# ScalarE's order of a step: a block's turned rows copied ahead of the first corners

### What is the reference?

```python
def _bilinear_sample(xb, py, px):
    ...
    corners = [(y0, x0, (1.0 - ay) * (1.0 - ax)), (y0, x0 + 1.0, (1.0 - ay) * ax), (y0 + 1.0, x0, ay * (1.0 - ax)), (y0 + 1.0, x0 + 1.0, ay * ax)]
    for yc, xc, wgt in corners:
        ...
        out = out + g * (wgt * valid.astype(xb.dtype))[None]
    return out

def _deform_forward(x, weight, bias, p_weight, p_bias):
    pout = _conv2d(x, p_weight, p_bias)
    o1, o2, m = jnp.split(pout, 3, axis=1)
    ...
    sampled = jax.vmap(_bilinear_sample)(x, py, px)
    sampled = sampled * mask[:, None]
    out = jnp.einsum('bckhw,ock->bohw', sampled, w) + bias[None, :, None, None]

def _moe(tokens, router_w, w1, b1, w2, b2):
    ...                                  # top 2 of 8 experts, shares in `combine`
    for e in range(E):
        h = jax.nn.gelu(tokens @ w1[e] + b1[e], approximate=False)
        y = h @ w2[e] + b2[e]
        out = out + combine[:, e:e + 1] * y

x = x + _L0_conv_ref(_ln_c(x), ...)
t = _to_tokens(x)
t = t + _L0_ffn_ref(_ln_t(t), ...)
```

### What does the change do?

In ScalarE's list `take_block(b)` (the copy of the block's turned rows to `zinT`), with `first_weights` for block 0 alone, moves from behind the first corners, the tanh of the routing shares and the mask's tanh to directly behind `keep_pair(j)`. The next block's weights, `w1e`, stay where they were. No instruction is added or taken away, and the other engines' lists are the same.

```diff
                 for j in range(PAIRS):
                     if on["B"]:
                         keep_pair(j)
+                    if (b := block_at(i, j, BEGUN)) is not None:
+                        if b == 0:
+                            first_weights(b)
+                        take_block(b)
+                    if on["B"]:
                         if PAIRS * g + j + LEAD < PAIRS * groups:
                             first_corner(PAIRS * g + j + LEAD)
                     if j == 16 and on["M"]:
...
                     if j == 9 and on["P"]:
                         squash_mask(p)
-                    if (b := block_at(i, j, BEGUN)) is not None:
-                        if b == 0:
-                            first_weights(b)
-                        take_block(b)
-                        if not is_late(b):
-                            next_weights(b)
+                    if (b := block_at(i, j, BEGUN)) is not None and not is_late(b):
+                        next_weights(b)
                     if (b := block_at(i, j, HIDDEN)) is not None:
                         hidden_block(b)
```

### Where does the old version spend its time?

One profiled execution on the slowest core, in us unless ns is written; L12 is line 12 of the kernel. 1 busy time (PEld: TensorE's weight loads), 2 busy tenths in 40 slices (PEclk: granted clock), 3 DMA queues, 4 the chain that ended last, 5 costly groups with the idle time before them and its releaser, 6 DMA issues.

```text
span 2776.1 us, 52938 instructions
## 1 busy us (share of the span) xinstructions
PE 2497.0 (90%) x14164; PEld 2048.4 (74%) x14164; DVE 2132.3 (77%) x6795; ACT 1483.5 (53%) x3547; POOL 1946.6 (70%) x1842
## 2 busy tenths in 40 slices
PE   5688878999899999999999999999899999998896
PEld 3467666787788877787788877788777877877663
DVE  4689887889788887888788888888687777785332
ACT  3444445565556655555556555565455555554452
POOL 2488876777777776777777777777777777774642
PEclk8899999999999999999999999999999999999996
DMA  5989888999999998999999999999999999984653
GB/s 171 353 316 353 324 322 309 339 346 332 347 326 348 355 340 322 343 337 329 337 349 339 359 337 337 344 331 333 321 311 332 321 330 336 348 312 162 189 172 99
DMA packets 344283, 868.09 MB, mean 313 GB/s; under 512 B 45868, under 2 KB 162740, under 8 KB 343864
## 3 DMA queue, kind: packets, MB, share of 16 engines
q0 software_dynamic: 193664, 684.44, 68.3%
q1 hardware_dynamic: 150328, 180.28, 19.2%
HBM read 723.90 MB, written 140.65 MB: 311 GB/s over the span
## 4 chain that ended last, share of the span: by engine, by line
PE 61%; DVE 11%; DMA 8%; issue 7%; POOL 7%; ACT 4%; SPq 1%; ACTq 0%; DVEq 0%; POOLq 0%
PE ps_conv L1216 22%; PE ps_f L1236 8%; PE ps_y L1259 8%; DVE samp L910 6%; DMA patch<-patch_table,idx_ring 6%; PE ps_t L1192 6%; PE ps_m L1149 5%; POOL patch L594 4%; PE ps_n L1331 2%; PE ps_f L1227 2%; ACT samp L684 2%; PE ps_n L1294 1%; POOL z_rows L547 1%; DMA zin<-z_rows 1%; PE ps_n L1328 1%
## 5 line engine op out<-in xcount | busy, mean ns | idle before, releaser
L910 DVE SCALAR_TENSOR_TENSOR samp<-patch,w_ring,samp 128x256 f32<-128x256 f32 x3456 | 1498.4, 476 | 303.6 <-ACT samp L684 300.9
L594 POOL DMA_INDIRECT patch<-patch_table,idx_ring x1152 | 1253.5, 1088 | 466.3 <-issue 267.7
L1216 PE MATMUL ps_conv<-convw,sampT 128*128 128x256 f32 x4608 | 1119.3, 384 | 27.3 <-ACT sampT L691 27.2
L1216 PEld LDWEIGHTS ps_conv<-convw,sampT 128*128 128x128 f32 x4608 | 838.8, 193 | 124.3 <-ACT sampT L691 32.9
L684 ACT ACTIVATE samp<-patch,w_ring 128x256 f32<-128x256 f32 x1152 | 538.1, 512 | 193.0 <-DMA patch<-patch_table,idx_ring 187.7
L691 ACT COPY sampT<-ps_t 128x512 f32<-128x512 f32 x576 | 338.5, 588 | 362.0 <-PE ps_t L1192 360.0
L1236 PE MATMUL ps_f<-zinT,w1e 128*128 128x128 f32 x2384 | 334.4, 284 | 70.1 <-ACT zinT L719 68.4
L1236 PEld LDWEIGHTS ps_f<-zinT,w1e 128*128 128x128 f32 x2384 | 300.0, 193 | 125.1 <-ACT zinT L719 120.3
L1259 PE MATMUL ps_y<-w2s,hT 128*128 x1304 | 345.5, 388 | 48.2 <-DVE yout L944 47.5
L1192 PE MATMUL ps_t<-ident,samp 128*128 128x128 f32 x2304 | 355.7, 278 | 32.4 <-DVE samp L910 32.3
L568 POOL DMA_INDIRECT ygot<-y_rows,yslot x256 | 269.2, 1052 | 155.4 <-issue 69.2
(11 more groups left out here) (152 smaller groups left out, 1983.2 us busy)
## 6 DMA issues: line engine op xcount, KB each, us to landing
zin<-z_rows SPq DMA_DIRECT2D x326, 136.0 KB
y_rows<-yout SPq DMA_DIRECT2D x326, 128.0 KB
patch_table<-xt SPq DMA_DIRECT2D x96, 256.0 KB, 6.7
patch<-patch_table,idx_ring POOLq DMA_INDIRECT x1152, 6.7
xb<-xg SPq DMA_DIRECT2D x32, 512.0 KB, 6.8
out<-shared SPq DMA_DIRECT2D x32, 512.0 KB, 5.1
shared<-xg SPq DMA_DIRECT2D x24, 512.0 KB, 6.7
patch<-xg SPq DMA_DIRECT2D x8, 512.0 KB, 5.1
```

What stands on the lines that cost most here:

```text
L594: nc.gpsimd.indirect_dma_start(patch[:, n % GRING], None, table, bass.IndirectOffsetOnAxis(idx_ring[:, g % RING, s:s + 1], 0)).then_inc(s_ ...
L910: ins = nc.vector.scalar_tensor_tensor(samp[:, n % SRING], src, w_ring[:, g % RING, c, s:s + 1], samp[:, n % SRING], ALU.mult, ALU.add)
L1216: ins = nc.tensor.matmul(dst, sampT[:, j % TRING, h, cc], convw[:, k, cc], start=False, stop=(k == TAPS - 1 and cc == CC - 1), skip_group_ ...
```

### How long did it take before?

| | before |
|---|---|
| time, median of 3 runs | 2769.07 us (2768.53 to 2775.81) |
| profiled execution, its own time | 2777.97 us |
| its span | 2776.1 us |
| TensorE (PE) busy | 2497.0 us, 90% |
| VectorE (DVE) busy | 2132.3 us, 77% |
| GpSimd (POOL) busy | 1946.6 us, 70% |
| ScalarE (ACT) busy | 1483.5 us, 53% |
| HBM traffic | 311 GB/s over the span |
| chain that ended last, shares by engine | PE 61%, DVE 11%, DMA 8%, issue 7%, POOL 7%, ACT 4% |

### What was predicted before the run?

It took TensorE to bound the kernel, busy 289.47 of 300 us, with GpSimd close behind. Of TensorE's 68.4 us wait 40% was kept, 27 us: 2769 - 27 = 2742 us, range 2712 to 2770.

### Did it help?

The edit saved 1.7% of the run time.

| | before | after |
|---|---|---|
| time, median | 2772.44 us (4 runs) | 2727.18 us (4 runs, 2721.81 to 2732.69) |
| ratio | | 0.9833, 95% interval 0.9807 to 0.9859 |
| profiled execution, its span | 2776.1 us | 2727.1 us |
| TensorE busy | 2497.0 us | 2476.8 us |
| TensorE idle, the span less its busy time | 279.1 us | 250.3 us |

The kernel became 45 us faster.

A forecast was written before the change was run, and what follows sets the result against it.

The forecast's parts named there:

- What bounds the kernel: Steady stretch: TensorE bounds the kernel where the change acts, busy 289.47 of 300 us, with GpSimd close behind.
- The wait for the block's rows goes: TensorE before the hidden product: nearly all of its 68.4 us idle time, in 46 waits, can go from there.
- A late gather as the source of the long waits, not the corner's own time: ScalarE's copy to `zinT`: corners' 0.91 us can't make waits averaging 1.5 us, longest 4.7; a late gather can.
- 40% kept: Whole kernel: of TensorE's 68.4 us wait, 40% stays gained, 68.4 x 0.4 = 27 us.
- The place of the loss: VectorE's blends: a late gather still holds them, and TensorE running ahead meets it one or two pairs later.
- almost no time left: GpSimd, steady stretch: some 298 of 300 us taken by work and issue, so it can hardly issue gathers sooner.
- Later corners would cost: VectorE's wait for corners, already 300.9 us: corners come 0.36 us later in 326 block steps, 117 us in all.
- The rival: Slower kernel, about 2789 us, if a sixth of 117 us reaches TensorE and GpSimd eats the gain; slower: 0.09.

### Why the prediction had the direction and sized the gain too low

The main cause: in a block's step ScalarE made two first corners, and waited for their gathers, ahead of a copy that TensorE needed at once; the change takes both off the hidden product's path. TensorE's idle time before that product fell from 68.4 to 20.7 us, its weight loads' wait from 120.3 to 29.4 us, and the span by 49 us (2776.1 to 2727.1 us). The cause had two parts of about equal worth. With the gathers' waits alone put back ahead of the copy the kernel took 2750 us (ratio 0.9910, against 0.9843 of the change): 0.67% or 18 us by ratios. With two other small copies ahead of it, which hold it up by 0.61 us, the kernel took 2768 us, with the same copies behind it 2746 us: 0.68% or 19 us. The two add to 37 of some 43 us (1.57%), with an uncertainty of some 10 us on the first and 7 us on the second by estimate from the intervals of the ratios. The corners had held the copy up by 0.81 us and not 0.61, so in proportion their part would be some 25 us, an estimate; the runs don't tell the rest apart.

Point by point:

- **What bounds the kernel: right.** TensorE was busy 289.47 of 300 us in a steady stretch, and relieving it shortened the span. That the 47.7 us taken from its waits at the hidden product nearly equal the 49 us of the span comes of two effects that cancel, as the fourth point shows.
- **The wait for the block's rows goes: right in place, a little high in size.** "Nearly all of the 68.4 us can go": 47.7 us went. Of the 20.7 us left, 15.6 us are in the first steps of groups. They can't go by this order, since ScalarE still copies the turned pair (0.59 us) and then the rows (0.38 us), and TensorE has nothing else to do meanwhile; in 15 of these steps it was idle 0.73 us.
- **A late gather as the source of the long waits, not the corner's own time: half of the cause.** For the longest waits it holds: put back alone, the gathers' waits made waits of up to 5.3 us, and own time alone none above 2.2 us. But the prediction argued from a mean of 1.5 us and a longest wait of 4.7 us that own time couldn't make such waits, and in 15 first steps of groups TensorE was idle exactly 1.52 us with no gather late: ScalarE's copy of the pair, then 0.81 us of corners, then the copy of the rows. With the new order in first steps alone the kernel took 2760 us, a gain of 13 us. Own time was worth about as much as the gathers: the 19 waits with a late gather ahead made 36.4 of the 68.4 us, the 27 others 32.0 us.
- **40% kept: the step that failed.** The prediction took 68.4 x 0.4 = 27 us; 45 us came, two thirds of the 68.4 us. Three things were wrong in it.
  - The term left out: the sum counted only TensorE's idle time and took its busy time as fixed. The whole idle time fell from 279.1 to 250.3 us, by 28.8 us, which is 42% of the 68.4 (34.3 us or 50% in a second trace of the changed kernel). But the busy time fell too, by 20.2 us (15.8 us in the second trace), and 15.3 us of that are the hidden product's own 2384 matmuls, 334.4 to 319.1 us. A weight load that comes late behind matmuls in flight costs no idle time, but the busy time goes with the number of such loads: the kernel before had 139 of them, the changed one 5. With the new order in first steps alone there were still 139, and the hidden product took 332.6 us. Counted without its overlap with the matmuls before it, the hidden product's busy time fell by 23.6 us, and no other group of TensorE's instructions changed by more than 4 us. That late loads are what lengthened it is read from this order of the kernels, not tested by itself.
  - The place of the loss: it was to be VectorE's blends, met one or two pairs later. TensorE's wait for them before it turns a pair went from 32.3 to 29.3 us. The loss was at the result product, which waited 13.2 us for ScalarE's Gelus (0 before) and 56.8 us for VectorE's last step of an older block (47.5 before): 22.5 us more, against the 47.7 us less at the hidden product (14.8 against 45.1 us in the second trace).
  - The reason given for 40%: that GpSimd had "almost no time left", 298 of 300 us. In that stretch it is nearly so. Its waits there, in the kernel before (us in total, times, longest us):

```profile
POOL patch L594 <- issue: 31.9, 107, 0.3
POOL patch L594 <- DVE samp L910: 13.0, 26, 3.2
POOL z_rows L547 <- issue: 9.1, 30, 0.3
POOL ygot L568 <- issue: 8.8, 29, 0.3
```

  About 0.30 us stands before each of its 207 indirect DMAs, also before those whose wait the view puts down to VectorE, and before none of its 16 small operations; so it was taken up for 231.34 + 62 = 293 of 300 us, with 5.6 us to spare. But one full stretch isn't the kernel. From 500 to 2500 us the same view has this line:

```profile
POOL patch L594 <- DVE samp L910: 131.9, 175, 4.2
```

  Less 0.30 us of issue in each of the 175 waits (52 us) this leaves 79 us in 2000, or 4%, in which GpSimd waited for VectorE to free a patch: more than the 1.6% that the kernel gained. After the change it was 98.4 us in 164 waits, or 49 us without the issue time. So GpSimd did not hold the gain at the size forecast, and that the idle time kept came out at 42 to 50% all the same is luck.
- **Later corners would cost: a real cost, too small at 0.36 us to turn the sign.** The rival had 2789 us if a sixth of the delay reached TensorE. Its delay of 117 us was too large: the corners start 0.27 us after the copy to `zinT`, not 0.36, and the last 55 of the 326 blocks have no corners in their steps, so it is about 70 us. After the change VectorE's wait for the corners was 293.6 us, against 300.9. But with the corners put a further 0.6 us back, and 0.1 us of work added, the kernel lost 0.7 to 0.8% (17 to 22 us), and VectorE waited 327.3 us for them. So their delay does seem to reach the end once it is larger. What the 0.27 us cost within the change was not measured by itself.

The clock explains little of the gain. After the 2.71 us gap shown for the kernel before, TensorE ran its eight matmuls in 2.08 us instead of 1.16, and its granted clock was half of full speed, the lower level of 1.2 GHz:

```profile
1346.00:1350.00 4.00, 1.29 (x7) 0.95 1.03 380
1350.00:1354.00 4.00, 4.00 (x18) 0.50 1.03 410
```

(the windows view of TensorE in the kernel before: window, length, busy, granted clock, DMA share, GB/s). So a gap of that length can cost more than itself. It doesn't always: after gaps of 3.27 us (ended at 709.3) and 2.28 us (ended at 1162.2) in the same trace the granted clock stayed at full speed, 2.4 GHz. And such stretches were rare: in windows of 4 us from 500 to 2500 us, the lost clock (length times one less the granted clock) added up to 13.6 us in the kernel before, and to 6.5 and 12.0 us in two traces of the changed one, whose spans are 2727.1 and 2726.0 us. So in that stretch at most some 7 us of the gain could be the clock's, and in the second trace 2 us. Over the whole span the mean granted clock was 0.969 before and 0.972 and 0.973 after, but it does not order the kernels: with the gathers' waits put back it was higher still, 0.974, at a span of 2746.5 us. What the lower clock of the opening and closing stretches costs was not measured.

### What carries over to other kernels?

In an engine's own list, put the instruction that another engine is about to need ahead of those that only fill a ring, and above all ahead of those that wait for a DMA: here it was worth 1.6% without one instruction less, about half for the waits on the DMA and half for plain working time. Read the two shares apart, by the count and the longest of the waits: here few and long was a late transfer, many and short, or always the same, was own work. Look at busy time as well as idle time when an input comes sooner: here 20 of the 49 us came out of what the profile counts as busy. Before calling a feeding engine full, take its waits on others less the issue time that stands before each of its DMAs, and take them over more than one short stretch: here 5.6 us were to spare in 300, but for VectorE alone 79 us in 2000.

### What was not expected of the hardware?

ScalarE's copy of the same 512 columns from SBUF took 0.62 us as one instruction. As two it took 0.41 us each, which overlap to about 0.72 us, so about 0.1 us was the price of one more instruction. What follows the copy could start 0.53 us after its start with one instruction, and 0.61 us with two. A copy that lies early in a list costs in two ways, by what it holds up directly and by everything behind it: 0.6 us of such work in a block's step was worth 19 us by the first way, and with its added 0.1 us some 17 to 22 us by the second.

A matmul whose weights come late behind others in flight shows no idle time, but its busy time seems to grow: the 2384 matmuls of the hidden product took 334.4 us with 139 such loads and 319.1 us with 5. No run tests this by itself.
